# Scan of a selective state space: keys and queries repeated over the partitions by DMA instead of TensorE and ScalarE

### Which function is being tuned?

```python
xz = xn @ in_proj_w.T
xl, z = jnp.split(xz, 2, -1)
...                                   # convolution over 3 tokens
xc = jax.nn.silu(xc)
xdbl = xc @ x_proj_w.T
dt_in, k, q = jnp.split(xdbl, [DT_RANK, DT_RANK + D_STATE], -1)   # 8, 8, 8 columns
dtv = dt_in @ dt_head_w.T

def step(S, inp):
    x_t, dt_t, k_t, q_t = inp
    d = jax.nn.sigmoid(dt_t + dt_b)
    k2 = k_t * k_t
    d = d / (1.0 + d * jnp.sum(k2, -1, keepdims=True))
    S = S * (1.0 - d[:, :, None] * k2[:, None, :]) + (d * x_t)[:, :, None] * k_t[:, None, :]
    y_t = jnp.einsum('bdn,bn->bd', S, q_t) + Dp * x_t
    return (S, y_t)
...
y = y * jax.nn.silu(z)
h_red = y @ reduce_w.T
```

### What does the change do?

The keys and queries leave the path through TensorE and ScalarE. `longhorn_inputs` writes the 8 rows of queries and the 8 of keys to two scratch tensors in DRAM. From there a DMA for each row and chunk reads the line of 512 numbers once for each of the 128 partitions into `kk` or `qq`. The queue of SP waits until the last tile of a chunk has used a pair's keys (or queries) and then issues the two DMAs of the next chunk. Only the 8 rows of decays (`nk2`) still go through the 0-1 matrix, so a chunk has 8 such rows and not 24. Two of the three 0-1 matrices are gone, and several buffers of `longhorn_inputs` share their space. The keys and queries are now the float32 rows themselves.

```diff
--- before.py
+++ after.py
@@ -2102,7 +2102,21 @@
 XD = 96 + K3
 
 
-def longhorn_inputs(nc, dram, xn, xc, xd, xd_parts, picks, beside):
+def fetch_keys(sp, broadcast, c, p):
+
+    cols = slice(c * CH, (c + 1) * CH)
+    for x in range(2 * p, 2 * p + 2):
+        sp.dma_start(broadcast["kk"][:, x, :], broadcast["k_lines"][x, cols].partition_broadcast(D)).then_inc(broadcast["kk_loaded"][p], 16)
+
+
+def fetch_queries(sp, broadcast, c, p):
+
+    cols = slice(c * CH, (c + 1) * CH)
+    for x in range(2 * p, 2 * p + 2):
+        sp.dma_start(broadcast["qq"][:, x, :], broadcast["q_lines"][x, cols].partition_broadcast(D)).then_inc(broadcast["qq_loaded"][p], 16)
+
+
+def longhorn_inputs(nc, dram, xn, xc, xd, xd_parts, pick, broadcast, beside):
 
 
 
@@ -2117,13 +2131,13 @@
         acc2 = [s.sb(f"acc2{b}", [D, T]) for b in range(2)]
         sum_k = s.sb("sum_k", [XD, D // NCH])
         spread = s.sb("spread", [D, NCH, XD])
-        k_rows = s.sb("k_rows", [96, T])
+        k_rows = acc[0][0:96]
         sq = s.sb("sq", [XD, T])
         den, inv = s.sb("den", [D, CH]), s.sb("inv", [D, CH])
-        part1, part2 = s.sb("part1", [XD, T], BF16), s.sb("part2", [XD, T], BF16)
-        rest = s.sb("rest", [XD, T])
+        part1 = part2 = s.sb("part", [XD, T], BF16)
+        rest = sq
         masks = s.sb("masks", [XD, 2])
-        picks_f = [s.sb(f"pick_{x}", [XD, NS, D]) for x in range(2)]
+        pick_f = broadcast["qq"][0:XD].rearrange("p a b -> p (a b)")[:, 0:NS * D]
 
 
         xl_ps = s.ps("xl", [D, NCH, CH])
...
@@ -2149,11 +2163,19 @@
                         sp.dma_start(sum_k[:], dram["lh_sum_k"]).then_inc(S["x_loaded"], 16)
                         sp.dma_start(masks[:], dram["lh_masks"]).then_inc(S["x_loaded"], 16)
                         sp.dma_start(flat(spread[:]), dram["lh_spread"]).then_inc(S["x_loaded"], 16)
-                for dst, src in zip(picks_f, ("lh_pick_nk2", "lh_pick_k")):
-                    sp.dma_start(flat(dst[:]), dram[src]).then_inc(S["picks_loaded"], 16)
+                sp.dma_start(pick_f, dram["lh_pick_nk2"]).then_inc(S["pick_loaded"], 16)
                 beside(sp)
-                sp.wait_ge(S["picks_ready"], 1)
-                sp.dma_start(flat(picks_f[0][:]), dram["lh_pick_q"]).then_inc(S["last_pick_loaded"], 16)
+                sp.wait_ge(S["xd_stored"], 1)
+                sp.dma_start(broadcast["q_lines"], xd[64:64 + NS, :]).then_inc(broadcast["first_written"], 16)
+                sp.wait_ge(S["k_ready"], 1)
+                sp.dma_start(broadcast["k_lines"][:, 0:CH], xd[32:32 + NS, 0:CH]).then_inc(broadcast["first_written"], 16)
+                sp.wait_ge(broadcast["first_written"], 32)
+                sp.wait_ge(S["pick_ready"], 1)
+                for p in range(NS // 2):
+                    fetch_keys(sp, broadcast, 0, p)
+                    fetch_queries(sp, broadcast, 0, p)
+                sp.wait_ge(S["k_ready"], NCH)
+                sp.dma_start(broadcast["k_lines"][:, CH:], xd[32:32 + NS, CH:]).then_inc(broadcast["rest_written"], 16)
 
             @block.gpsimd
             def _(pool):
@@ -2161,12 +2183,8 @@
                 for b in range(2):
                     pool.memset(xl[b][:, 0:2], 0.0).then_inc(S["padded"], 1)
                 pool.memset(xd[:], 0.0).then_inc(S["cleared"], 1)
-                pool.memset(xd_parts[:, T:], 0.0).then_inc(S["cleared"], 1)
-                pool.wait_ge(S["picks_loaded"], 32)
-                for n, dst in enumerate(picks):
-                    if n == 2:
-                        pool.wait_ge(S["last_pick_loaded"], 16)
-                    nc.gpsimd.tensor_copy(dst[:], picks_f[n % 2][:]).then_inc(S["picks_ready"], 1)
+                pool.wait_ge(S["pick_loaded"], 16)
+                nc.gpsimd.tensor_copy(flat(pick[:]), pick_f).then_inc(S["pick_ready"], 1)
 
             @block.tensor
             def _(pe):
...
@@ -2348,10 +2367,8 @@
         def refills(n):
             out = []
             for p in range(PAIRS_N):
-                for back, items in ((2, range(4, 6)), (1, range(2, 4)), (0, range(2))):
-                    end = n - back
-                    if end >= 0 and end % PER == PER - PAIRS_N + p and end + PAIRS_N < N:
-                        out += [(end // PER + 1, p, m) for m in items]
+                if n % PER == PER - PAIRS_N + p and n + PAIRS_N < N:
+                    out += [(n // PER + 1, p, m) for m in range(ITEMS)]
             return out
 
         row_at, z_at, feeds = {}, {}, 0
@@ -2371,6 +2388,14 @@
             @block.sync
             def _(sp):
                 beside(sp)
+                sp.wait_ge(broadcast["rest_written"], 16)
+                for c in range(1, NCH):
+                    for p in range(PAIRS_N):
+                        n = c * PER - PAIRS_N + p
+                        sp.wait_ge(S["b_ready"], 2 * n + 2)
+                        fetch_keys(sp, broadcast, c, p)
+                        sp.wait_ge(S["qs_ready"], n + 1)
+                        fetch_queries(sp, broadcast, c, p)
 
             @block.gpsimd
             def _(pool):
@@ -2394,7 +2419,7 @@
                         make_a(n + 2)
                     pool.wait_ge(S["st_ready"], 2 * n + 2)
                     if k % NT == 0:
-                        pool.wait_ge(S["taken"], row_at[k // NT, p, ITEMS - 1])
+                        pool.wait_ge(qq_loaded[p], 32 * (k // NT + 1))
                     if n >= QS:
                         pool.wait_ge(S["y_ready"], n - QS + 1)
                     nc.gpsimd.tensor_tensor(qs[n % QS][:], st[n % ST][:], qq[:, 2 * p:2 * p + 2, :],
@@ -2408,7 +2433,7 @@
                     feed = row_at[chunk, p, m]
                     if feed > 2:
                         pe.wait_ge(S["taken"], feed - 2)
-                    nc.tensor.matmul(feed_ps[:, feed % 2, :], picks[m // 2][:, 2 * p + m % 2, :], xd_parts[:, chunk * CH:chunk * CH + CH],
+                    nc.tensor.matmul(feed_ps[:, feed % 2, :], pick[:, 2 * p + m, :], xd_parts[:, chunk * CH:chunk * CH + CH],
                                      start=True, stop=True).then_inc(S["fed"], 1)
 
                 def project_dt(k):
@@ -2474,15 +2499,9 @@
 
                 def take_row(chunk, p, m):
                     if chunk:
-                        n = chunk * PER - PAIRS_N + p
-                        if m < 2:
-                            wait_a(n)
-                        elif m < 4:
-                            act.wait_ge(S["b_ready"], 2 * n + 2)
-                        else:
-                            act.wait_ge(S["qs_ready"], n + 1)
+                        wait_a(chunk * PER - PAIRS_N + p)
                     act.wait_ge(S["fed"], row_at[chunk, p, m])
-                    nc.scalar.activation((nk2, kk, qq)[m // 2][:, 2 * p + m % 2, :], feed_ps[:, row_at[chunk, p, m] % 2, :],
+                    nc.scalar.activation(nk2[:, 2 * p + m, :], feed_ps[:, row_at[chunk, p, m] % 2, :],
                                          ACT.Copy).then_inc(S["taken"], 1)
 
                 def gate(k):
@@ -2572,7 +2591,7 @@
                     k, p = n // PAIRS_N, n % PAIRS_N
                     dve.wait_ge(S["dx_ready"], k + 1)
                     if k % NT == 0:
-                        dve.wait_ge(S["taken"], row_at[k // NT, p, 2 + j])
+                        dve.wait_ge(kk_loaded[p], 32 * (k // NT + 1))
                     if n:
                         dve.wait_ge(S["st_ready"], 2 * (n - 1) + j + 1)
                     V.tensor_tensor(b_ps[:, j, :], dx_ps[:], kk[:, 2 * p + j, :], ALU.mult).then_inc(S["b_ready"], 1)
...
@@ -2711,13 +2729,19 @@
 
             with Scope(nc, "l1s") as b:
                 xc = b.sb("xc", [D, NT, T])
-                xd = b.sb("xd", [XD, T + CH])
-                xd_parts = b.sb("xd_parts", [XD, T + CH], BF16)
-                picks = [b.sb(f"pick_{x}", [XD, NS, D], BF16) for x in ("nk2", "k", "q")]
+                xd = b.sb("xd", [XD, T])
+                xd_parts = b.sb("xd_parts", [XD, T], BF16)
+                pick = b.sb("pick", [XD, NS, D], BF16)
+                kk, qq = b.sb("kk", [D, NS, CH]), b.sb("qq", [D, NS, CH])
+                k_lines, q_lines = (nc.dram_tensor(f"{x}_scratch", [NS, T], F32, kind="Internal").ap() for x in "kq")
+                first_written, rest_written = b.sem("first_written"), b.sem("rest_written")
+                kk_loaded, qq_loaded = ([b.sem(f"{x}_loaded{p}") for p in range(NS // 2)] for x in ("kk", "qq"))
+                broadcast = dict(kk=kk, qq=qq, k_lines=k_lines, q_lines=q_lines, first_written=first_written,
+                                 rest_written=rest_written, kk_loaded=kk_loaded, qq_loaded=qq_loaded)
                 ls_weights, ls_loaded = longhorn_weights(b), b.sem("ls_loaded")
-                longhorn_inputs(nc, dram, xn, xc, xd, xd_parts, picks,
+                longhorn_inputs(nc, dram, xn, xc, xd, xd_parts, pick, broadcast,
                                 beside=lambda sp: fetch_longhorn(sp, dram, ls_weights, ls_loaded))
```

(13 more changed lines are left out.)

### What did one profiled run look like?

One profiled execution on the slowest core, in us unless ns is written; L12 is line 12 of the kernel. 1 busy time (PEld: TensorE's weight loads), 2 busy tenths in 40 slices (PEclk: granted clock), 3 DMA queues, 4 the chain that ended last, 5 costly groups with the idle time before them and its releaser, 6 DMA issues. The chain is left out here.

```text
span 1593.5 us, 30665 instructions
## 1 busy us (share of the span) xinstructions
PE 1163.3 (73%) x6884; PEld 714.3 (45%) x6884; DVE 1311.9 (82%) x6998; ACT 710.2 (45%) x1899; POOL 889.4 (56%) x1517
## 2 busy tenths in 40 slices
PE   4679895787777777879777777777777777455553
PEld 2134331232332333324676766666767676233221
DVE  4645565798998998976788888888888886999996
ACT  3522395646547456422533333333333334454531
POOL 1000010798998998974365656565656564444555
PEclk9879997789889898989555555555555556776655
DMA  3035230000000000006300000000000000000000
GB/s 95 7 99 181 86 91 10 1 0 1 0 0 1 1 0 1 0 20 136 40 0 7 3 3 7 0 7 0 7 0 7 7 0 7 1 6 6 6 6 7
DMA packets 80295, 34.07 MB, mean 21 GB/s; under 512 B 57668, under 2 KB 73527, under 8 KB 80023
## 3 DMA queue, kind: packets, MB, share of 16 engines
q1 hardware_dynamic: 80230, 33.42, 8.6%
HBM read 28.82 MB, written 4.33 MB: 21 GB/s over the span
## 5 line engine op out<-in xcount | busy, mean ns | idle before, releaser
L2587 DVE TENSOR_TENSOR_SCAN ls_st<-ls_a,ls_carry,ls_b_ps 128x512 f32<-128x512 f32 x192 | 234.0, 1258 | 27.9 <-ACT ls_a L2500 27.9
L2400 POOL TENSOR_TENSOR ls_qs<-ls_st,ls_qq 128x1024 f32<-128x1024 f32 x96 | 225.3, 2356 | 34.2 <-DVE ls_st L2587 19.9
L1967 ACT ACTIVATE tc_wb<-tc_state_ps 128x34 f32<-128x34 f32 x257 | 51.2, 199 | 324.1 <-PE tc_state_ps L1955 323.5
L2439 PE MATMUL ls_y_ps<-ls_qs,top_ident 128*128 128x512 f32 x384 | 185.3, 630 | 6.8 <-POOL ls_qs L2400 6.8
L2387 POOL TENSOR_TENSOR ls_a<-ls_sig,ls_nk 128x1024 f32<-128x1024 f32 x72 | 169.2, 2350 | 9.9 <-ACT ls_nk L2485 9.9
L2500 ACT ACTIVATE ls_a<-ls_a 128x1024 f32<-128x1024 f32 x96 | 100.9, 1055 | 160.2 <-POOL ls_a L2387 124.3
L1955 PE MATMUL tc_state_ps<-l1t_grad,l1t_up 128*64 128x17 f32 x1024 | 164.1, 268 | 0.0
L1955 PEld LDWEIGHTS tc_state_ps<-l1t_grad,l1t_up 128*64 128x64 f32 x1024 | 153.7, 227 | 0.0
L1943 PE MATMUL tc_p_ps<-tc_wb,l1t_ab 128*64 128x17 f32 x512 | 93.6, 264 | 75.8 <-DVE tc_wb L2043 72.7
L1803 POOL COPY l1t_raw<-l1t_kT 128x32 f32 (+1 forms) x65 | 13.6, 209 | 216.8 <-PE tc_state_ps L1955 216.8
L2439 PEld LDWEIGHTS ls_y_ps<-ls_qs,top_ident 128*128 128x128 f32 x384 | 79.9, 210 | 113.6 <-issue 97.1
(11 more groups left out here) (442 smaller groups left out, 3519.4 us busy)
## 6 DMA issues: line engine op xcount, KB each, us to landing
moe_share<-comb_scratch SPq DMA_DIRECT2D x64, 128.0 KB, 2.8
l_moe_w<-in_moe_w SPq DMA_DIRECT2D x34, 192.0 KB, 2.5
turned_scratch<-l1t_token SPq DMA_DIRECT2D x8, 256.0 KB, 3.0
l1t_rows<-turned_scratch SPq DMA_DIRECT2D x8, 256.0 KB, 5.4
emb_ids_i<-in_ids SPq DMA_DIRECT2D x1, 1024.0 KB, 4.9
l1t_raw<-in_cos SPq DMA_DIRECT2D x4, 256.0 KB, 3.4
l1t_tokens<-in_sin SPq DMA_DIRECT2D x4, 256.0 KB, 4.4
hidden_scratch<-l1t_zbar SPq DMA_DIRECT2D x8, 128.0 KB, 3.2
```

The costliest lines, as they stand in the source:

```text
L2400: nc.gpsimd.tensor_tensor(qs[n % QS][:], st[n % ST][:], qq[:, 2 * p:2 * p + 2, :], ALU.mult).then_inc(S["qs_ready"], 1)
L2439: mm = nc.tensor.matmul(y_ps[:], ident[:], qs[n % QS][:, j, :], start=False, stop=(p == PAIRS_N - 1 and j == 1))
L2587: V.tensor_tensor_scan(st[n % ST][:, j, :], a_[p][:, j, :], b_ps[:, j, :], carry[:, k % NT, 2 * p + j:2 * p + j + 1], ALU.mult, ALU.add).t ...
```

### How fast was the old version?

| | us |
|---|---|
| median of 3 runs | 1595.52 (1595.04 to 1596.18) |
| profiled execution | 1595.6 |
| span of its trace | 1593.5 |
| busy PE, DVE, ACT, POOL | 1163.3, 1311.9, 710.2, 889.4 |
| scan: first and last start of the product with the queries (L2400) | 287.6, 704.0 |

### Faster or slower?

The edit saved 0.75% of the run time.

The changed kernel took 1583.75 us (median of 4 runs, 1581.86 to 1585.9) where the kernel before took 1595.85 (1595.04 to 1596.57): a ratio of 0.9925, 95% interval 0.9908 to 0.9942, 12.1 us. The profiled execution took 1585.9 us, the span of its trace is 1584.1. A later comparison of the two, with 6 and 11 runs, gave 0.9925 (0.9909 to 0.9942) again. Single times of one kernel lie up to 8 us apart, so the rest is read from the stages of the traces.

What follows compares the result with a forecast made beforehand. VectorE sets the pace inside a chunk, GpSimd close behind with 394.5 us of products. Removing copies ahead of "plus one" gains 18 to 31 us by GpSimd, about 27 by VectorE; taking 22 with transfers hidden gives 1573.5 us, range 1565 to 1586.

Steps and rivals of the forecast that it cites:

- The gain in the scan: Second layer's scan, start and three chunk changes: 16 of 24 copies ahead of "plus one" go, gaining 18 to 31 us.
- the sum: Second layer's scan: GpSimd's limit gives 18 to 31 us gain, VectorE's about 27; 22 us was taken.
- Nearly all of the waits going: VectorE's scans, start and chunk changes: nearly all of the 27.9 us in five waits for ScalarE's "plus one" goes.
- GpSimd keeps its waits for TensorE's read-outs: Second layer's scan: GpSimd's 13.7 us of waits stay, so it ends at 688 us, not 674.5.
- The transfers: Each chunk's 4.2 MB takes 24 us, or 14 at full DMA share, and should be hidden in the scan.
- the one on the start: Before the first chunk: the time from 260 to 292 us serves to hide its transfers likewise.
- The strongest way to the other side: Broadcasts at 100 GB/s, 42 us a chunk, some 11 us late at four places: 1618 us; chance of slower 0.08.

### Why was the prediction right, and which term it left out?

**The gain in the scan was right in mechanism and size.** The prediction said that ScalarE's copies of keys and queries stand in front of its "plus one" at the start and at the three changes of chunk, and that VectorE's waits of 27.9 us for it would nearly all go. They went to 7.9 us (8.1 in the second trace), and the scan from its first to its last product became 20.5 us shorter (433.1 to 412.6), where the sum said 22. With the queries alone moved to DMA, and so 16 copies to a chunk left of 24, the waits were 14.6 us and the scan 420.6: the scan's time goes with the copies left in ScalarE's queue. This is the main cause of the gain.

**Nearly all of the waits going was too much.** 7.9 us are left, in waits of up to 3.5 us; other kernels with the same 8 copies to a chunk had 9.8 and 11.5. The copies of the decays' rows remain, and in the changed kernel they wait 19.7 us for their matmuls, which stand in TensorE's queue behind the read-outs. That this keeps the 7.9 us was not tried by itself.

**That GpSimd keeps its waits for TensorE's read-outs (the sums of the products with the queries) was right**: 12.4 us where 13.7 were taken over.

**The transfers are all but hidden in the scan, with less room than was thought.** The prediction expected 24 us for a chunk's 4.2 MB, or 14 at a full DMA share, by scaling up 178 GB/s at a share of 0.58. At a share of 1.02 the chip moved 163 to 171 GB/s of these lines: a busy DMA engine moves little over half of what the scaling gave, and only the slow figure was of use. The prediction counted 16 us from where the first keys are free to where they are needed, and 31 more to the last queries. That was all but enough: VectorE waited once, for 1.1 us, for the last keys of the second chunk, which landed 10.4 us after their issue. With the 48 broadcasts of the later chunks left out, the scan was 412.8 us long and with them 412.6, so they cost less than the 3 us by which this length varies.

**The step that failed is the one on the start.** It said that from 260 to 292 us there is time for the first chunk's lines. For the data that is so. But the queue that issues them belongs to the stage of inputs, and that stage ends when its last issue is done. The 16 broadcasts and the write of the remaining keys held the queue from 257.4 to 277.6 us; the computing engines were ready at about 269.5, and from 270 to 276 none of them was busy. The way from the shared reciprocal to the scan's stage grew from 22.6 to 30.7 us. Two kernels show it. With eight of the broadcasts and that write issued in the scan's stage, the way is 22.2 us again and the kernel takes 1576.36 us, ratio 0.9896 (0.9872 to 0.9919), where the change alone has 0.9925. With one DMA for two lines, so half the issues for the same bytes, the way is 22.2 us too and the ratio 0.9904.

**The outcome.** The change gained 20.5 us in the scan and lost 8.1 us between the two stages: 12.4 us, and 12.1 were measured between the medians. The predicted 1573.5 us was right for the gain and lacked this cost; with it the sum would have been 1581.6. The two profiled executions differ by only 9.4 us (spans of 1593.5 and 1584.1), because 3.6 us more pass behind the scan in the changed one (from its last product to the end, 884.5 us before and 888.1 changed). The second trace of the changed kernel has 886.7, the one with the eight later issues 885.2 and the one with the first broadcasts split in two halves of the partitions 884.6, with the same code there; I take this for the spread between executions, and have no cause for it.

**The strongest way to the other side**, broadcasts at 100 GB/s that come late, did not happen: they ran at 148 GB/s or more with the DMA engines busy, and the only wait for one was that of 1.1 us.

**What stays open** is the law of the issue. In the changed kernel an issue went from 0.4 to 1.5 us once five of 256 KB were out, and with 512 KB once three were out. With 128 KB, issued little faster than the data moved, it rose only at the end, from 0.6 to 0.7 to 0.9 us. That fits a queue that slows when between 1.0 and 1.3 MB are outstanding (an estimate from these counts: the issue behind 4 x 256 or 2 x 512 KB is still quick, the one behind 5 x 256 KB is not) and then takes 1.2 to 1.9 us for an issue of whatever size. It fits a limit on the number of 2 KB lines as well, and no run tells the two apart or tests such a rule alone.

The Trainium skill, page "DMA: Bandwidth & Descriptors", says under "Anatomy of one DMA — SWDGE (gpsimd) path" that the generation of descriptors is small and that many can be emitted before the cost shows; it is stated for GpSimd's path. SP's queue, which is another path, behaves so for the first issues here (0.4 us each) and not for the later ones (1.5 us). Its section "Rules for kernel authors" advises against splitting a transfer into disjoint halves of the partitions; the kernel that did so agrees, with 1.9 us more from the reciprocal to the scan's stage and 4.3 us more in all.

### What carries over to other kernels?

A DMA whose data is hidden still takes time on the queue that issues it, and where stages end together, the last issue belongs to the stage's end: look from when to when the queue is issuing, not only when the data lands. Issue ahead of the boundary only what the next stage needs first, the rest behind it, and bring with one DMA what fits into one. To find what a DMA can carry, take the GB/s of a like transfer at a DMA share near 1, and don't scale up from a half-busy stretch.

### What did the runs show of the hardware?

- Lines of 2 KB repeated over 128 partitions from DRAM moved at 148 to 178 GB/s with all 16 DMA engines busy (share 1.00 to 1.07), whether a DMA carried 128, 256 or 512 KB. The experts' stage, with weights among them, moved 178 GB/s at a share of 0.58.
- Behind a backlog an issue from SP took 1.2 to 1.9 us for 256 KB and 1.5 to 1.8 for 512 KB, and also 1.50 for 64 KB of weights and 1.31 for the write of the remaining keys; without one it took 0.32 to 0.43 us for 256 KB and 0.36 to 0.47 for 512. An issue of 128 KB to 64 partitions took 0.6 us with and without other transfers under way, and 0.7 to 0.9 behind 26 of them.
- The last keys of the second chunk, issued behind its other lines, landed 10.4 us after their issue; its first keys landed 3.8 to 4.3 us after theirs.
- TensorE's granted clock was at the lower of its two levels, 1.2 GHz (0.50), from 264 to 292 us of the changed kernel. TensorE had had no matmul since about 258 when it fell, and its matmuls had begun again at 278 when it rose.
